# A decoder layer with a gated delta rule: output weights scaled three ticks later, and 1/|k|² sent to the inverse by a block transpose

### Which function is being tuned?

```python
mixed = silu(causal_conv4(hidden @ w_qkv))
q, k, v = split(mixed)                       # 16, 16 and 32 heads of 128
z = hidden @ w_z
beta = sigmoid(hidden @ w_b)
g = -exp(A_log) * softplus(hidden @ w_a + dt_bias)
q = q / sqrt(sum(q * q) + 1e-6) * 128 ** -0.5
k = k / sqrt(sum(k * k) + 1e-6)
for each position:                           # per batch and value head
    S = S * exp(g)
    delta = (v - k @ S) * beta
    S = S + outer(k, delta)
    o = q @ S
og = o * silu(z)
on = og * rsqrt(mean(og * og) + 1e-6) * norm_w
y = on.reshape(B, S, 32 * 128) @ w_out
```

### Which lines change?

In the main loop the scaling of WO for the next key head stood at k % 4 == 3 for head k // 4 + 2, in the tick that issues the load. It now stands at k % 4 == 2 for head k // 4 + 1, which is the head whose load was issued three ticks before. The scaling of head 1, at k == 0, goes to k == 2 with the others. For the scale 1/|k|², VectorE now writes each reciprocal twice side by side into 32 columns over four steps, and transposes them in 32x32 blocks into RK; the DRAM tensor `k_scale`, its stores, its load and their semaphore are gone.

```diff
 def store_x(n):
 ...
-    sp.wait_ge(sem["r2"], n + 1)
-    for c in range(4):
-        sp.dma_start(rk_scr[j % 2, c, 4 * g:4 * g + 4].rearrange("b s -> s b"),
-                     at(SM, C_R2 + (n % 8) * 4, [[1, 4]], 32 * c, 32),
-                     allow_slow_non_contiguous=True).then_inc(sem["st_rk"], 16)
 def load_x(j):
 ...
-    sp.wait_ge(sem["st_rk"], 256 * (j + 1))
-    sp.dma_start(at(RK, 0, [[1, 32]]), rk_scr[j % 2].rearrange("c b (o s) -> (c b) o s", o=1).broadcast_to([64, 2, 32])
-                 ).then_inc(sem["ld_xb"], 16)
 # GpSimd, tick n
-if 0 <= k < NSTEP and k % 4 == 3 and k // 4 + 2 < HK:
-    scale_wo(k // 4 + 2)
+if 0 <= k < NSTEP and k % 4 == 2 and k // 4 + 1 < HK:
+    scale_wo(k // 4 + 1)
 ...
-if k == 0:
-    scale_wo(1)
 # VectorE, inverse(j)
-dve.wait_ge(sem["ld_xb"], 32 * (j + 1))
+dve.wait_ge(sem["ld_xb"], 16 * (j + 1))
+dve.wait_ge(sem["rk"], j + 1)
 # VectorE, tick n
-dve.reciprocal(at(SM, C_R2 + (n % 8) * 4, [[1, 4]]), at(SM, C_NK, [[1, 4]])).then_inc(sem["r2"], 1)
+if n % 4 == 0 and n:
+    dve.wait_ge(sem["rk"], n // 4)
+dve.reciprocal(at(SM, C_R2 + (n % 4) * 8, [[2, 4], [1, 2]]), at(SM, C_NK, [[1, 4], [0, 2]])).then_inc(sem["r2"], 1)
+if n % 4 == 3:
+    dve.wait_ge(sem["r2"], n + 1)
+    dve.transpose(at(RK, 0, [[1, 32]]), at(SM, C_R2, [[1, 32]])).then_inc(sem["rk"], 1)
```

More of the change, by code:

```diff
@@ L29 @@
 SEMS = """ld_x ld_small ld_kq ld_v ld_z ld_wo0 ld_wo1 ld_rows0 ld_rows1 ld_rows2 ld_ctx ld_c st_rows0 st_rows1 st_out
-st_x st_rk ld_xb st_t st_tn ld_tt ld_ta tn
+st_x ld_xb st_t st_tn ld_tt ld_ta tn
 cst idn xt_ps x_raw x_hi x_lo ba_ps ab pos e_ab u_ab ln_u inv_u a_exp sp gcum gcum_sb hj gt_ps gt_sb
 hi_kq lo_kq hi_v lo_v hi_z lo_z wo_scaled
-kq_proj kq_tap3 kq_conv kq_silu sq nq_mm nq dg nk r2 sk kq_mm bp
+kq_proj kq_tap3 kq_conv kq_silu sq nq_mm nq dg nk r2 rk sk kq_mm bp
 dec dec_exp inv
@@ L148, in decoder_layer @@
         x_scr = nc.dram_tensor("x_blocks", [2, 4, 32, 32, 32], f32).ap()
-        rk_scr = nc.dram_tensor("k_scale", [2, 4, 16, 32], f32).ap()
         tt_scr = nc.dram_tensor("tt_blocks", [2, 4, 32, 32, 32], f32).ap()
@@ L272, in store_x @@
                     if j >= 2:
-                        sp.wait_ge(sem["ld_xb"], 32 * (j - 1))
+                        sp.wait_ge(sem["ld_xb"], 16 * (j - 1))
                     for c in range(4):
```

### What did one profiled run look like?

How to read it: one execution, slowest core, us unless ns; L and a number is a source line. 1 busy time by engine, 2 the same in 40 slices (tenths; PEclk the granted TensorE clock), 3 DMA queues, 4 the chain that set the end, 5 groups by cost and what they waited for, 6 DMA issues and landing times.

```text
span 2543.2 us, 48142 instructions
## 1 busy us (share of the span) xinstructions
PE 2223.3 (87%) x17852; PEld 1781.6 (70%) x17852; DVE 1732.9 (68%) x3456; ACT 1521.2 (60%) x3517; POOL 765.4 (30%) x672
## 2 busy tenths in 40 slices
PE   4559989879898988889898989889897799999998
PEld 4448877768787877778787878778786455555555
DVE  5589687858677777768677777767733755555543
ACT  3346666657576666657575656566564756666622
POOL 1424333524243433434253333433223100001000
PEclk7779999989999999889998989999897989999999
DMA  3643435343434436255353435432113000000000
GB/s 78 61 56 63 63 42 69 47 64 46 57 50 62 61 44 77 40 64 50 55 65 44 62 42 66 51 60 35 30 30 114 1 1 1 9 1 9 1 9 9
DMA packets 301511, 113.65 MB, mean 45 GB/s; under 512 B 247497, under 2 KB 278753, under 8 KB 301281
## 3 DMA queue, kind: packets, MB, share of 16 engines
q1 hardware_dynamic: 301280, 110.58, 31.1%
HBM read 82.84 MB, written 27.66 MB: 43 GB/s over the span
## 4 chain that ended last, share of the span: by engine, by line
issue 33%; PE 32%; POOL 15%; DMA 8%; DVE 6%; SPq 4%; ACT 1%; POOLq 0%; DVEq 0%; ACTq 0%
DMA EB<-decay_rows 7%; PE ps L1545 4%; PE ps L1537 4%; PE ps L1554 4%; POOL SM L504 4%; PE ps L1325 3%; POOL SZ L506 3%; POOL EB L432 3%; PE ps L1477 2%; POOL EB L436 2%; PE ps L1468 2%; PE ps L1416 1%; PE ps L1339 1%; PE ps L1197 1%; SPq L279 1%
## 5 line engine op out<-in xcount | busy, mean ns | idle before, releaser
L788 DVE SCALAR_TENSOR_TENSOR A<-ps,CW,A 128x508 f32<-128x508 f32 (+2 forms) x768 | 516.5, 733 | 151.2 <-ACT A L585 147.1
L989 DVE TENSOR_TENSOR BP<-ps,EB 128x512 f32<-128x512 f32 x256 | 159.5, 681 | 157.9 <-PE ps L1416 116.6
L1197 PE MATMUL ps<-XH,WH 128*128 128x512 f32 x512 | 231.1, 451 | 31.1 <-DVE A L788 23.7
L1325 PE MATMUL ps<-WO,DL 128*128 128x256 f32 x1024 | 245.7, 394 | 0.2 <-ACT TTF L697 0.2
L499 POOL TENSOR_SCALAR SM<-SM 128x8 f32<-128x8 f32 x64 | 12.6, 197 | 690.9 <-ACT DL L604 435.2
L1198 PE MATMUL ps<-XL,WH 128*128 128x512 f32 x512 | 216.0, 422 | 1.0 <-issue 1.0
L1199 PE MATMUL ps<-XH,WL 128*128 128x512 f32 x512 | 216.0, 422 | 0.0
L1325 PEld LDWEIGHTS ps<-WO,DL 128*128 128x128 f32 x1024 | 194.6, 195 | 30.2 <-ACT DL L591 0.8
L740 ACT ACTIVATE SC<-ps,A 128x128 f32<-128x128 f32 x512 | 140.6, 388 | 110.9 <-DVE A L1107 110.0
L1310 PE MATMUL ps<-IDN,SZ 128*128 128x128 f32 x512 | 83.4, 314 | 127.7 <-POOL SZ L506 124.5
L1004 DVE TENSOR_TENSOR SZ<-SZ,ps 128x512 f32<-128x512 f32 x128 | 87.4, 687 | 153.6 <-PE ps L1351 153.6
(11 more groups left out here) (211 smaller groups left out, 5541.4 us busy)
## 6 DMA issues: line engine op xcount, KB each, us to landing
EB<-decay_rows SPq DMA_DIRECT2D x128, 256.0 KB, 10.2
x_blocks<-BP SPq DMA_DIRECT2D x256, 32.0 KB
X<-x_blocks SPq DMA_DIRECT2D x16, 512.0 KB, 12.1
tt_blocks<-TI SPq DMA_DIRECT2D x16, 512.0 KB, 2.6
tn_blocks<-TM SPq DMA_DIRECT2D x16, 512.0 KB, 2.6
TTF<-tt_blocks SPq DMA_DIRECT2D x256, 32.0 KB, 1.9
TA<-tn_blocks SPq DMA_DIRECT2D x192, 32.0 KB, 2.3
WR<-in_L_attn_w_qkv_dram SPq DMA_DIRECT2D x32, 128.0 KB, 8.6
```

What stands on the lines that cost most here:

```text
L788: dve.scalar_tensor_tensor(acc, ps(i, 0, [[128, 4], [1, 128 - s]]), at(CW, tile * 4 + 3 - s, [[1, 1]]), acc, ALU.mult, ALU.add).then_inc(s ...
L989: dve.tensor_tensor(slot(n, h * 1024 + v * 256, [[512, 2], [128, 2], [1, 128]]), ps(2 + h, 0, [[256, 2], [128, 2], [1, 128]]), at(EB, (n % ...
L1197: pe.matmul(out, sa, ma, start=(kt == 0), stop=False)
L1325: t = pe.matmul(ps(7 - i, b * 256, [[1, 256]]), at(DL, (4 * i + 2 * b + v) * 128, [[1, 128]]), at(WO, (k // 4 % 2) * 512 + v * 256, [[1, 2 ...
```

### How fast was the old version?

| | before |
|---|---|
| time, median of 2 runs | 2547.43 us |
| profiled execution: time, span | 2545.9 us, 2543.2 us |
| mean granted TensorE clock | 0.927 |
| PE (TensorE) busy | 2223.3 us, 87% |
| PEld (weight load) busy | 1781.6 us, 70% |
| DVE (VectorE) busy | 1732.9 us, 68% |
| ACT (ScalarE) busy | 1521.2 us, 60% |
| POOL (GpSimd) busy | 765.4 us, 30% |
| DMA packets, data moved | 301511, 113.65 MB |
| k_scale stores | 256 of 0.5 KB |

### What did the forecast say?

TensorE was taken as the bound, except where GpSimd's queue waits for output weights once in four ticks. From 2547 us: less 125 (wait), less 33 (clock), plus 15 (new waits) gives 2404 us; 2365 to 2460 us in 8 of 10 cases.

### What happened to the run time?

Change in run time: -5.1%.

The changed kernel took 2413.49 us (median of 11 runs, 2395.80 to 2427.31) where the kernel before took 2540.52 us (median of 10, 2529.59 to 2558.07). The ratio is 0.9489, 95% interval 0.9459 to 0.9520: 127 us less.

The account below looks back on a forecast made before the run.

Parts of the forecast that it names:

- The bound and the wait: TensorE bounds, except once in four ticks, when GpSimd's queue waits for the output weights: 333.6 us idle over 16 scalings.
- The size of the wait: At the product SZ: nearly all of TensorE's 124.5 us goes, 8.3 us at each of 15 places.
- new waits when the ticks close: Allowance for waits that come up once the ticks shorten: 15 us added back.
- The clock: Stage right after each stall: clock rises from 0.83 to 0.93, some 2.2 us shorter, another 33 us over 15.
- The other half: Dropping the k_scale stores, 1.88 us of the DMA-issuing queue per tick, for a small VectorE transpose: counted as nothing.
- The way to no gain: Loads bunch up, TA and TTF land late behind the q and k weights, TensorE waits there: about 2530 us.

### Why was the prediction right, and where it missed?

The prediction was 2404 us with a range of 2365 to 2460 us, and the time was 2413.49 us.

**The bound and the wait.** It said that TensorE bounds the kernel, except where GpSimd's in-order queue waits for the output weights ahead of the norms that TensorE needs. That was right, and the end of this stall is the main cause of the gain: 13 waits of 4.3 to 9.6 us, 104 us in all, in the ticks that load weights. With the scaling put three ticks later and nothing else changed, the kernel took 2409.82 us for 2510.16 us on the same chip, GpSimd's 333.6 us of waiting for the weights went to nothing and TensorE's wait for the product SZ went from 124.5 to 25.4 us. The Trainium skill, in "DMA: Bandwidth & Descriptors", section "Rules for kernel authors", advises to issue a DMA early, compute, and wait on its semaphore late. The runs agree: a wait 71.5 us after the issue cost nothing, one in the tick of the issue cost TensorE 8.0 us on average.

**The size of the wait.** It read TensorE's 124.5 us at SZ as 8.3 us at each of 15 places and took off all of it. They are 32 waits: the 13 above, 18 of 0.3 to 1.4 us at other ticks, and one of 7.0 us at the end of the recurrence that every kernel here keeps. The measured fall was 94.3 us, to 30.2, since small waits at other ticks remain. It gave back 15 us for new waits when the ticks close. Those for VectorE's taps and gated product grew by 20.9 + 8.6 = 29.5 us. The two errors lie the same way. Against them, waits of 28.2 us in the small solves, not in the sum, vanished. All of TensorE's time not busy fell by 106 us, for 125 - 15 = 110 us forecast.

**The clock.** It forecast 33 us from the granted clock, worked out from a stretch at 0.83 that it took to follow a stall; the stretch also holds the last 4 us of that stall. TensorE's busy time fell by 43.7 us for the same instructions, in a run with the highest clock of its kind (0.959; the others had 0.945 to 0.954). The stretches at 0.83, 0.94 and 0.95 in a group of ticks with stalls of 8.5 and 9.5 us ran at 1.00 without these. Eight transposes took 1.97 us right behind the stall of 8.5 us, and 1.09 us in the kernel after. The Trainium skill, in "TensorE: Matmul & The Clock Gate", section "What's actually happening", says that the engine's clock falls from 2.4 to 1.2 GHz when it goes idle and returns with activity. The trace agrees in kind: a mean of 0.83 is a stretch spent partly at 1.2 GHz, and TensorE had been idle just before.

**The other half.** The step that failed is the one that counts nothing for the scale 1/|k|² going by a block transpose instead of through DRAM ("I count nothing for either"): it priced the stores to `k_scale` by their 1.88 us on the issuing queue alone. By itself, with the scaling left at its old place, the block transpose took the kernel to 2399.40 us from 2510.16 us, about as much as the late scaling. The 4-byte pieces of those stores had made the large loads behind them late: the weights landed 11.9 us after issue with them and 5.9 us without, which cut TensorE's stalls in the ticks that load weights from 8.0 to 2.5 us on average. With the same stores in pieces of 16 bytes (which puts the scales in another order, for the same work) the weights also landed in 5.9 us and the kernel took 2434.64 us. The transpose also ended the 28.2 us of short waits in the small solves.

That the total came out near the forecast all the same is in part luck. The term put at nothing is large by itself, and it adds little only because both halves remove largely the same idle time. On a chip where the kernel before took 2544.35 us, the late scaling alone took 2426.14 us and the whole change 2407.72 us. So the transpose added some 18 us; the intervals of the two ratios overlap (0.9436, from 0.9354 to 0.9518, and 0.9540, from 0.9479 to 0.9601).

The Trainium skill, in "DMA: Bandwidth & Descriptors", section "Rules for kernel authors", says that a strided last dimension lowers to one descriptor per element and is to be made contiguous. The traces agree: going from 4 values each on its own to 4 together took the packets under 512 B from 247497 to 222920, 24577 fewer; the 256 stores of 128 values are 32,768 pieces of one value or 8,192 pieces of four, which is 24576 fewer.

**The way to no gain.** It feared that loads of TA and TTF would bunch up behind the weights for q and k once the ticks close. They did not, and not only because the small pieces went away in the same change, where the two issues that took 7.14 us before took 1.55 us: with the late scaling alone and the stores kept, the same two issues still took 6.32 us, yet TensorE waited only 2.8 us for TA. With every small store issued twice and the scaling at its old place a wait of that kind came: TensorE waited 57.2 us for a part of TA that ScalarE copies, ScalarE stood idle for 203.4 us ahead of the copies before it, for something that the profile does not name, and the kernel took 2831.72 us, where the kernel before took 2544.35 us on that chip. That late loads are behind it is likely and not shown.

Two things stay open. The short waits of TensorE in the small solves carry no releaser in the profile. They go with the small pieces (28.2 us with them, 87.4 us with twice as many, 17.6 us with the scaling late and the stores kept, none in the kernel after or with pieces of 16 bytes), but what waits there wasn't shown. And whether 16-byte pieces are cheap for being fewer or for no longer lying side by side in DRAM wasn't separated.

### What carries over to other kernels?

Before pricing a wait on a transfer by where it stands, ask also why the transfer lands late: its issue-to-landing time against its size, and which transfers are issued just ahead of it. An in-order queue that holds both a wait for a load and work that another engine needs should meet that wait as late as the data's first use allows. When two edits each act on the same stall, price them together, not one by one: here each alone was worth 4 to 5% and both 5 to 6%.

### What did the runs show of the hardware?

The 4-byte pieces cost far more than their bytes. The main queue's packets took 31.1% of 16 engines over 2543.2 us before, and 19.6% over 2434.8 us with the same stores in 16-byte pieces. That is 12,655 less 7,636, or some 5,000 engine-us for 32,768 pieces of 4 bytes against 8,192 of 16, an estimate of 0.15 us for each of the small ones, if those of 16 bytes cost nothing and other packets are not slowed beside them. With every store issued twice the share was 35.3% over 2831.4 us, 15,992, so 32,768 pieces more took some 3,300 engine-us more, 0.10 us each. Against this the average packet of the kernel after took 0.192 × 16 × 2393.3 / 262112 = 0.028 us. All k_scale stores together carry 128 KB of the 113.65 MB moved. The block transpose that replaces them took 0.21 us on VectorE, sixteen times:

```profile
L1047 DVE STREAM_TRANSPOSE RK<-SM x16: 211/211/214, 104.1 to 1618.9; 128x32 f32<-128x32 f32 x16
```
